# Self-attentions pipelined over the batches, token mixing and queries in halves, first context chunk loaded ahead

## The edit

Six parts: (1) in both self-attentions TensorE's order becomes, per batch, projections of the next batch between the turns, the scores and the values of this and the last one; maxima are negated and given to the exponential as a bias, one exponential per head, which also adds up the sum; VectorE scales the probabilities before they are turned; ScalarE and VectorE share the copies of the turned ones; V's 32 columns of a head are the weights, so that the output comes out turned already. (2) The attention's residual and norm are merged into its end. (3) The mixed tokens are made in halves of two batches. (4) The squares of token mixing are awaited one by one, and the first turn of the next norm comes before the last product. (5) The queries of cross attention 1 are made in halves of two batches. (6) Its first context chunk is loaded once the mixing is done, and split on ScalarE and VectorE during token mixing (before: after the spill of x; ScalarE and GpSimd, after the queries).

```diff
 # ScalarE, self_attention
-                for b in range(B):
-                    act.wait_ge(*own("s_out", b + 1))
-                    act.activation(Pm[:, :], Pm[:, :], ACT.Exp, bias=float(layer)).then_inc(ms["e_out"], 1)
...
+                def exponentials(b, half):
+
+                    if b and half == 0:
+                        act.wait_ge(*own("pt_pe", 4 * b))
+                    act.wait_ge(*own("nb", 2 * b + half + 1))
+                    for j in (2 * half, 2 * half + 1):
+                        for g in range(GROUPS):
+                            n = j * GROUPS + g
+                            act.activation(Pm[:, n * N:(n + 1) * N], ps[:, j, g * N:(g + 1) * N], ACT.Exp, scale=HD ** -0.5, bias=nbm[:, n:n + 1],
+                                           accum_out=hsum[:, b % 2, n:n + 1]).then_inc(ms["e_out"], 1)
...
+                for b in range(1, B):
...
+                    squares(b)
+                    if b >= 2:
+                        turned_out(b - 2, 2)
+                    roots(b)
+                    set_table(ACT.Exp)
+                    if b >= 2:
+                        output(b - 2)
+                    exponentials(b - 1, 0)
+                    if layer == 1:
+                        out_of_bank(b, 2)
+                    exponentials(b - 1, 1)
+                    if b + 1 < B:
+                        set_table(ACT.Sqrt)
...
+                    turned(b)
 # VectorE, self_attention
+                def normalised(b):
+                    parts = 2 if b + 1 < B else 4
+                    for q in range(parts):
...
+                        dve.wait_ge(*own("e_out", b * HEADS + (q + 1) * n))
+                        dve.reciprocal(rsum[:, hs], hsum[:, b % 2, hs])
+                        dve.drain()
+                        for first in range(q * n, (q + 1) * n, GROUPS):
+                            part = slice(first, first + GROUPS)
+                            dve.tensor_tensor(P3[:, part], P3[:, part], rsum[:, part].unsqueeze(2).to_broadcast([P, GROUPS, N]), ALU.mult).then_inc(ms["nrm"], 1)
...
                 for b in range(B):
+                    if layer == 0:
+                        add_bias(b, 0)
+                        add_bias(b, 1)
+                    if b >= 2:
+                        turned_out(b - 2, 1)
+                        turned_out(b - 2, 3)
+                    sums(b)
+                    if b:
+                        maxima(b - 1, 0)
+                        maxima(b - 1, 1)
+                    unit(b)
+                    if layer == 0:
+                        add_bias(b, 2)
+                    if b:
+                        normalised(b - 1)
...
+                summed(u, 0, update)
+                normalised(B - 1)
+                turned_out(B - 1, 3)
+                summed(u, 1, update)
+                summed(u, 2, update)
+                for b in range(B - 1):
+                    scaled(u, b)
+                summed(u, B - 1, update)
+                scaled(u, B - 1)
 # TensorE, self_attention
+                def values(b):
...
+                    for g in range(GROUPS):
+                        for j in range(J):
+                            col, at = 2 * D + (g * J + j) * HD, (j * GROUPS + g) * N
+                            i = pe.matmul(ps[j * HD:(j + 1) * HD, o_bank(b), g * N:(g + 1) * N], qkv[:, b, col:col + HD], PTm[:, at:at + N], start=True, stop=True)
...
+                norm_turn(u, (0, 1) if layer else (0,))
+                projection(0, 0)
+                norm_turn(u, (2,) if layer else (1,))
+                projection(0, 1)
+                norm_turn(u, (3,) if layer else (2,))
+                projection(0, 2)
+                if layer == 0:
+                    norm_turn(u, (3,))
                 for b in range(B):
                     if b + 1 < B:
-                        scores(b + 1)
...
+                        projection(b + 1, 0)
+                    turn(b)
+                    if b + 1 < B:
+                        projection(b + 1, 1)
                     else:
...
+                        result(0)
+                    if b:
+                        turn_heads(b - 1)
+                    scores(b)
+                    if b:
+                        values(b - 1)
+                    if b + 1 < B:
+                        projection(b + 1, 2)
+                result(1)
+                result(2)
+                turn_heads(B - 1)
+                values(B - 1)
+                result(B - 1)
 # VectorE, token mixing (the split is new here)
+            dve.wait_ge(*later("zh_ready", 1))
+            dve.tensor_tensor(zl0[:, :, :], xT0[:, :, :], zh0[:, :, :].bitcast(f32), ALU.subtract).then_inc(xc["zl_ready"], 1)
             dve.wait_ge(fs["r_out"], B)
 # TensorE, token mixing and queries
-                    if b == 0:
-                        pe.wait_ge(fs["mix"], k + 1)
+                    if b % 2 == 0:
+                        pe.wait_ge(fs["mix"], b // 2 * KT + k + 1)
...
+                if b == B - 1:
+                    norm_turn(2, (0,))
+                for k in range(KT):
+                    if b == 0:
+                        pe.wait_ge(fs["k_out"], k + 1)
+                    i = pe.matmul(bank(b), kact[:, k, b * N:(b + 1) * N], wffT[:, 2, k, :], start=(k == 0), stop=(k == KT - 1))
+                i.then_inc(fs["v_pe"], 1)
...
-            norm_turn(2, range(B))
-            pe.wait_ge(ln["zt"], 3 * B)
+            def queries(half, n):
+
+                pe.wait_ge(ln["zt"], 2 * B + 2 * half + 2)
+                product(ps[:, 4 - 4 * half + n, half * T // 2:(half + 1) * T // 2], lambda k: wst[:, 0, k, n * P:(n + 1) * P],
+                        lambda k: zT[:, k, 2 * half:2 * half + 2, 1:N + 1]).then_inc(xc["qt_pe"], 1)
+            norm_turn(2, (1, 2))
             for n in range(KT):
-                product(bank(n), lambda k: wst[:, 0, k, n * P:(n + 1) * P], lambda k: zT[:, k, :, 1:N + 1]).then_inc(xc["qt_pe"], 1)
+                if n == KT - 1:
+                    norm_turn(2, (3,))
+                queries(0, n)
+            for n in range(KT):
+                queries(1, n)
 # SyncE
+            sp.wait_ge(fs["mix"], 4 * KT)
+            sp.dma_start(xT0[:, :, :], ctx[0, :, 0:X1.CHUNK].rearrange("(k p) n -> p k n", p=P)).then_inc(xc["x_ld0"], 16)
             sp.wait_ge(fs["x_ff"], B)
```

More of the change, by code:

```diff
@@ L396, in perceiver, with kt_bank, p_bank, o_bank @@
         ms = Signals("self")
-        per = dict(qkv_pe=12, qkv_out=12, sq=4, ss=4, nm=4, qk_ready=4, qkt_pe=8, qt_out=4, kt_out=4, qm=4, s_pe=4, s_out=4, e_out=4,
-                   pt_pe=16, pt_out=16, av_pe=4, ao=4, aot_pe=4, aot_a=2, aot_d=2, y_pe=4, x_att=4)
+        per = dict(qkv_pe=12, qkv_out=12, sq=4, ss=4, nm=4, qk_ready=4, qkt_pe=8, qkt_out=8, s_pe=4, nb=8, e_out=4 * HEADS, nrm=16,
+                   pt_pe=16, pt_a=8, pt_d=8, av_pe=4, ao=4, y_pe=4, x_att=4)
+        q_bank, k_bank, v_bank, qt_bank = 4, 5, 6, 7
+        def kt_bank(b):
+            return 6 if b + 1 < B else 5
+        def p_bank(b, g):
+            return (6, 7, 5, 6)[g] if b + 1 < B else (7, 4, 7, 4)[g]
+        def o_bank(b):
+            return 7 if b + 1 < B else 0
         fs = Signals("ff")
@@ L583, in _ @@
                 for c in range(X1.NC):
+                    if b == 0 and c == 0:
+                        continue
                     xT_, zh_, zl_ = chunk_of(b, c)
@@ L751, in _, with high, layer_norm @@
                         squares(b + 1, 0, t)
-            def layer_norm(u, bank0=0, ahead=lambda b: None):
+            def high(b, c):
+                xT_, zh_, zl_ = chunk_of(b, c)
+                act.wait_ge(*later(f"x_ld{c % 2}", (b * X1.NC // 2 + c // 2 + 1) * 16))
+                act.activation(zh_[:, :, :], xT_[:, :, :], ACT.Copy).then_inc(xc["zh_ready"], 1)
+            def layer_norm(u, bank0=0, ahead=lambda b: None, after=lambda b: None):
                 def turned(b):
@@ L759, in layer_norm @@
                 for b in range(B):
-                    if b == B - 1:
+                    if u == 0 and b >= 2:
+                        turned(b - 2)
+                    elif u and b == B - 1:
                         turned(0)
@@ L764, in layer_norm @@
                     act.activation(sd[:, b:b + 1], mv[:, b, 1:2], ACT.Sqrt, bias=eps[:, :]).then_inc(ln["sd"], 1)
-                for b in range(1, B):
+                    if b == B - 1:
+                        after(0)
+                for b in range(2 if u == 0 else 1, B):
                     turned(b)
+                    after(b)
             def self_attention(layer):
@@ L770, in own, with out_of_bank, squares @@
                     return ms[name], v + layer * per[name]
[L772 to L784, removed]
-                for b in range(B):
[L787 to L792, removed]
+                def out_of_bank(b, j):
+                    act.wait_ge(*own("qkv_pe", 3 * b + j + 1))
```

(208 more changed lines are left out.)

115 lines of the change are left out of this document (55 added, 60 removed).

## What the kernel has to compute

```python
x = x + cross_attention_0(context, layernorm(x), mask)
# self-attention of layer 0; layer 1 turns q and k by rope and adds 1.0 to the scores
qkv = layernorm(x) @ W_qkv + b_qkv
q, k = rmsnorm(q, qn_w), rmsnorm(k, kn_w)            # per head of 32
attn = softmax(q @ k.T * 32 ** -0.5)                 # per batch and head, 128 x 128
x = x + (attn @ v) @ W_proj + b_proj
# token mixing of layer 0
n = layernorm(x); prev = n shifted by one token
xr = mu_r * n + (1 - mu_r) * prev;  xk = mu_k * n + (1 - mu_k) * prev
x = x + sigmoid(xr @ W_r) * (square(relu(xk @ W_k)) @ W_v)
# layer 1
x = x + cross_attention_1(layernorm(x), context)     # 16 heads, 2048 keys
x = x + self_attention_1(layernorm(x))
x = x + experts(layernorm(x))                        # the best of 8 experts for each token
```

## The kernel as it stood

| of the page | us |
|---|---|
| profiled execution's own time | 1915.12 |
| span | 1913.4 |
| TensorE matmuls busy | 1807.6 (94%) |
| VectorE busy | 869.3 (45%) |
| ScalarE busy | 768.4 (40%) |
| GpSimd busy | 96.9 (5%) |
| 2048 matmuls with V's 32 columns as weights in cross attention 1 (128 x 128 moved) | 66.7 |

### One profiled run, no edit

One profiled execution on the slowest core, in us unless ns is written; L12 is line 12 of the kernel. 1 busy time (PEld: TensorE's weight loads), 2 busy tenths in 40 slices (PEclk: granted clock), 3 DMA queues, 4 the chain that ended last, 5 costly groups with the idle time before them and its releaser, 6 DMA issues.

```text
span 1913.4 us, 29097 instructions
## 1 busy us (share of the span) xinstructions
PE 1807.6 (94%) x12083; PEld 1242.7 (65%) x12083; DVE 869.3 (45%) x1973; ACT 768.4 (40%) x1164; POOL 96.9 (5%) x61
## 2 busy tenths in 40 slices
PE   6999999999999988987999999999999999898898
PEld 2577777777777644734777876876777646653333
DVE  6566466466555546431136217216414647422223
ACT  2235534544543623332358237427534814211111
POOL 0000000000000020000210110010020000100000
PEclk9999999999999989898999999999999998799999
DMA  4121121112022250001100110110013050349960
GB/s 150 44 89 50 45 89 50 41 49 94 1 89 78 89 177 0 1 0 66 45 23 2 45 44 2 45 45 1 24 45 110 2 199 1 109 173 379 390 233 23
DMA packets 63562, 150.29 MB, mean 79 GB/s; under 512 B 5072, under 2 KB 5072, under 8 KB 59344
## 3 DMA queue, kind: packets, MB, share of 16 engines
q1 hardware_dynamic: 63440, 148.57, 21.7%
HBM read 146.46 MB, written 2.10 MB: 78 GB/s over the span
## 4 chain that ended last, share of the span: by engine, by line
PE 75%; ACT 10%; DVE 6%; DMA 4%; DVEq 1%; SPq 1%; issue 1%; POOL 1%; ACTq 0%
PE ps L1477 9%; PE ps L1860 4%; PE ps L2005 4%; PE ps L1621 3%; PE ps L1811 3%; PE ps L1812 3%; PE ps L1813 3%; PE ps L1988 3%; PE ps L1838 3%; ACT SM L865 3%; PE ps L1593 3%; PE ps L1839 3%; PE ps L1840 3%; PE ps L1472 3%; PE ps L1851 3%; PE ps L1875 3%
## 5 line engine op out<-in xcount | busy, mean ns | idle before, releaser
L1334 DVE TENSOR_SCALAR_CACHE_REDUCE SM<-ps 128x512 f32<-128x512 f32 x256 | 164.7, 686 | 250.1 <-PE ps L1851 249.6
L1860 PEld LDWEIGHTS ps<-ident,SM 128*128 128x128 f32 x1024 | 110.4, 140 | 56.5 <-issue 31.7
L1860 PE MATMUL ps<-ident,SM 128*128 128x128 f32 x1024 | 131.7, 278 | 9.9 <-ACT SM L872 8.5
L865 ACT ACTIVATE SM<-SM,nb 128x2048 f32<-128x2048 f32 x64 | 128.4, 2012 | 0.0
L872 ACT ACTIVATE SM<-ps 128x512 f32<-128x512 f32 x176 | 94.5, 601 | 47.4 <-PE ps L1860 47.1
L1086 DVE CUSTOM_DVE_ANT_0 SM<-ps,mbias 128x512 f32<-128x512 f32 x128 | 83.5, 687 | 40.1 <-PE ps L1593 39.3
L860 ACT ACTIVATE V<-ps 128x512 f32<-128x512 f32 x64 | 38.2, 597 | 149.3 <-PE ps L1840 148.5
L1048 DVE SCALAR_TENSOR_TENSOR z<-ps,xrs,cK 128x512 f32<-128x512 f32 x64 | 48.0, 751 | 97.6 <-PE ps L1539 97.0
L710 ACT ACTIVATE SM<-ps 128x512 f32<-128x512 f32 (+1 forms) x128 | 58.1, 517 | 82.7 <-PE ps L1603 82.7
L855 ACT ACTIVATE KTs<-ps 128x512 f32<-128x512 f32 x64 | 38.3, 599 | 122.7 <-PE ps L1813 122.7
L1477 PE MATMUL ps<-Wqkv,zT 128*128 128x512 f32 x192 | 86.2, 606 | 0.0
(11 more groups left out here) (350 smaller groups left out, 3853.6 us busy)
## 6 DMA issues: line engine op xcount, KB each, us to landing
rowx<-in_ctx SPq DMA_DIRECT2D x16, 1024.0 KB, 7.5
w_first<-in_L_ffn_w SPq DMA_DIRECT2D x8, 2048.0 KB, 14.5
w_second<-in_L_ffn_w SPq DMA_DIRECT2D x8, 2048.0 KB, 12.7
w_second<-in_L_ffn_w SPq DMA_DIRECT2D x16, 1024.0 KB, 14.9
xTa<-ctx_t SPq DMA_DIRECT2D x8, 1024.0 KB, 5.1
xT_o<-ctx_t SPq DMA_DIRECT2D x8, 1024.0 KB, 5.1
xT<-ctx_t SPq DMA_DIRECT2D x8, 1024.0 KB, 5.2
xT_odd<-ctx_t SPq DMA_DIRECT2D x8, 1024.0 KB, 5.1
```

What stands on the lines that cost most here:

```text
L865: act.activation(row, row, ACT.Exp, scale=HD ** -0.5, bias=nb1[:, g % 2, h:h + 1], accum_out=rs1[:, g * X1.hpg + h:g * X1.hpg + h + 1]).th ...
L1334: dve.tensor_scalar(SM1[:, X1.half(b, g), h, c * X1.CHUNK:(c + 1) * X1.CHUNK], bank(h), 1.0, None, ALU.mult, ALU.max, accum_out=pm[:, h, c ...
L1860: m = pe.transpose(ps[:, turning(b, n), j * P:(j + 1) * P], SM1[:, X1.half(b, g), h, (4 * q + j) * P:(4 * q + j + 1) * P], ident[:, :])
```

## Expected

The prediction took TensorE's work, serial with the softmax chain, as the bound in the self-attentions. Gains of about 22 (first attention), 17 (second) and 12 us (token mixing and queries) summed to 51 us: 1864 us, range 1846 to 1888.

## Measured

The edit saved 2.4% of the run time.

The kernel takes 1867.72 us (median of 4 runs, 1865.62 to 1870.49), against 1913.72 us of the kernel before on the same chip: a ratio of 0.9761, 95% interval 0.9747 to 0.9775.

The account below looks back on a forecast made before the run.

Parts of the forecast that it names:

- token mixing and queries: Token mixing to first context chunk: 2 us at its first product, 1.5 squares, 3 to 5 norms, 6 chunk wait; about 12.
- The first attention: First self-attention: projections of neighbouring batches between scores and values, and a cheaper values step, give about 22 us.
- the earlier start: First self-attention: it starts 10 us earlier, under the norms; the second gets no early start.
- about 78 us of TensorE work: First self-attention: 56 us for 16 products plus turns, scores and values per batch, about 78 us against 108.
- an uncovered last batch: First self-attention: the last batch stays uncovered by 5 to 8 us.
- The second attention: Second self-attention: about 17 us gained, with VectorE longer because of rope and no early start.
- 13 to 15 us a batch for VectorE: Self-attentions: VectorE or ScalarE each needs 13 to 15 us a batch, just under TensorE's 15 to 16.
- The norms: Last norms of token mixing: 3 to 5 us gained, where 2.86 us were waited.
- The experts moved along: Expert weights: awaited after the attention and released by TensorE, so they move along with it.
- The way to the other side: Both attentions: an uncovered longer batch chain makes them longer than before, about 1921 us; chance of slower 0.03.
- the 28 us a batch: Both attentions: some 28 us for each batch if its longer chain is not covered.
- 4.8 us for the 16: Self-attentions: a batch's 16 exponentials of 128 columns, about 0.3 us each, take 4.8 us instead of 1.91.

## Afterwards

### Why the time was right, and two of its terms were not

The forecast of 1864 us lay 4 us from the measured 1867.72, and that closeness is in part luck. The sum was 51 us of gain, 22 and 17 for the two self-attentions and 12 for token mixing and queries. The first attention gave 6.2 us more than its term and the second 13.2 us less; 4.3 us that nobody had forecast, in the second cross attention and the experts, made up for some of the rest.

**The main cause.** Most of the 46 us is the first self-attention: 136.2 us before, 108.1 after. TensorE limits it, and lost 20.1 us of busy time (118.3 to 98.2), first of all in the values step (16.6 to 4.3 us), which now takes V's 32 columns as weights; its idle time fell by 8.0 us (17.9 to 9.9), since projections of the next batch run while a softmax is made. The rebuilt order carries the larger part, and the smaller values step pays only inside it. With the new order and the values step made to cost about what it did before (its matmuls issued four times), the first attention took 118.8 us (17.4 gained) and the kernel 1887.6 us; with the new values step alone, in the old order, it took 144.5 us (8.3 lost) and the kernel 1924.2 us, 12 us slower than before. The 17.4 us hold the earlier start and the merged end too (6.6 and 2.2 us, below), which were read from the traces and not run alone.

**The first attention, forecast at 22 us, gave 28.** The mechanism was right: about 78 us of TensorE work was the estimate, and the trace shows 82.5 with the norms' turns (98.2 less the 15.7 us output product of the cross attention). What was mis-sized is the step from the work to the gain. The terms named were 30 us less (78 of work in place of a stretch of 108), 10 from an earlier start, and 5 to 8 lost on an uncovered last batch: taken as stated that adds up to 32 to 35, and no term leads from there to 22. The trace has three parts. The first product begins 16.8 us after the start of the cross attention's output product instead of 23.4: 6.6 us and not 10, because that product keeps TensorE until 700 us. From there to the end of the last product it is 87.5 us instead of 106.9, 19.4 less. The norm behind it takes 3.7 instead of 5.9, 2.2 less, which had no term.

**The second attention, forecast at 17 us, gave 4.** The step that failed is the estimate of 13 to 15 us a batch for VectorE, "just under" TensorE's 15 to 16: it was taken as a load, not as a chain. From one ready q and k to the next, VectorE must have the scores' maxima (3.2 us) and then unit scaling and rope (5.6 us with its root's reciprocal) in a row, and only 7.1 us of products, 3.7 the last time, and 1.1 of values lie beside them. The turns of q and k followed each other by 19.3, 19.0 and 17.4 us. TensorE's work fell by 15.7 us there too, but its idle time rose from 5.5 to 17.4 us, and 14.1 of these are waits for rope; three of the four waits were also followed by products at the lower clock (5.53, 4.40 and 4.99 us against 3.60). Of the 3.8 us won, 1.7 are the cross attention's output product at the start of the stretch (14.0 us instead of 15.7), which the change does not touch. With rope left out the same stage took 106.0 us instead of 122.6; with operations of rope's length added to the first attention, that one went from 108.1 to 126.2 us. So what the second attention lacks is lost to rope on VectorE, and not to ScalarE's copies.

**A second miss in the same term:** the old second attention had little idle time to win. TensorE idled for 5.5 us there, against 17.9 in the first, and the forecast set the two only 5 us apart.

**Token mixing and queries, forecast at 12 us, gave 10.8,** and the parts differ: from the first product of token mixing to the start of its last products 3.4 us (30.9 to 27.6; forecast 3.5), from there over the norms to the first query product 0.7 (19.9 to 19.2; forecast 3 to 5), from the first query product to the first keys 6.7 (23.4 to 16.7; forecast 6). The norms are the part that failed: the half that could start early waits for ScalarE, which copies batch 1 after the root of batch 3 (2.55 us of idle time), and the chunk's subtraction, new on VectorE, puts off the gated sum that feeds the norm by about 1 us (the first new x comes 5.6 us after the start of the last products instead of 4.5). Not forecast were 2.3 us in the second cross attention, whose first keys no longer follow a wait of 7.15 us and run at full clock from the start. The parts of token mixing were read from the two traces and not run one by one.

**The experts moved along,** as forecast: from the last turn of the norm to the end 251.4 us before and 249.4 after.

**The way to the other side** (a longer softmax chain that isn't covered makes both attentions longer than before, 1921 us) did not come about. The nearest run, the new values step without the new order, gave 1924.2 us, but there only the first attention grew (8.3 us; the second 0.2), so the like number does not confirm the 28 us a batch behind that forecast.

### What to carry to other kernels

When two stages share code, size a pipelined order for each by its longest chain between two of the limiting engine's steps, not by the busy sum of each engine: in the second attention 3 us a batch more on VectorE's chain cost 16.6 us, and left 3.8 us of gain. Putting the narrow operand (32 columns) in as weights saved most of the values step's time (16.6 to 4.3 us), but it moved the normalisation ahead of the turn, and it paid only where other work of TensorE lay beside the longer chain. A wait cost more than its length where the clock fell behind it.

### What the runs showed that was not expected

- Operations of 12.6 us added on VectorE in the first attention made it 18.1 us longer: TensorE idled 12.4 us more, the granted clock fell from 0.97 to 0.91, and TensorE's busy time for the same instructions rose from 98.2 to 103.9 us.
- An exponential with its sum is two instructions on ScalarE, the activation and a read of the accumulator. 16 of them, of 128 columns each, take 5.6 us, where one over all 2048 columns without sums took 1.91; the forecast had 4.8 us for the 16.

```profile
731.02 5.58 ACT Pm L827 x32
```

This line is from the chain of waits of the changed kernel: x32 is 16 activations and 16 reads.
